# Layer 0 attention: key chunks in twos, key sums of two head pairs in four 32-column tiles, expert bias on GpSimd, the short arm laid out first

### What does this kernel compute?

```python
h = _layernorm(x) * (1 + ca) + sa
attn = softmax(einsum('bhid,bhjd->bhij', q, k) * SCALE)      # over the keys j
x = x + ga * (einsum('bhij,bhjd->bhid', attn, v) @ Wout + bout)
h = _layernorm(x) * (1 + cb) + sb
probs = softmax(h @ w_gate);  best = argmax(probs)           # top-1 of 8 experts
locations = cumsum(one_hot(best), axis=0) - 1                # over all tokens of all batches
kept = locations < 100
x = x + gb * (gate * kept) * (h @ w_expert + b_expert)
```

### Which lines change?

In layer 0 the list of steps is rewritten: `sc0` of chunks 0 and 1 stand together, then the `pv0` of chunks 2 and 3 of the pair before, then `sc0` of chunks 2 and 3, and the `pv0` of chunks 0 and 1. `PS` has room for two head pairs, and `z0` is done once per two pairs, with four matmuls that each fill a tile of 32 columns; the reciprocals and their transposes are regrouped to match, with `PS`, `zrow` and `rzb` as buffers of their own. The bias of the experts is no longer a one-row matmul on TensorE but two GpSimd operations ahead of the residual addition. The two arms of the branch change places in the program, and the last wait for the stores stands behind the branch. To make room, the layer-1 expert weights `ws` lie in the memory of layer 0's `w0`.

```diff
             for jc in range(NC):
-                add(k, "sc0", p, jc)
-                if jc:
-                    add(k, "sum0", p, jc)
-                elif prev[0] >= 0:
-                    add(prev[0], "pv0", prev[1], NC - 1)
...
-                if jc:
-                    add(k, "pv0", p, jc - 1)
...
-                if jc == 1 and prev[0] >= 0:
-                    add(prev[0], "z0", prev[1])
...
-                if jc in (1, 2):
-                    n = len(maxima) // 2
-                    steps.extend(maxima[n * (jc - 1):n * jc])
-                if jc == 3:
-                    steps.append(turned)
...
+            add(k, "sc0", p, 0)
+            add(k, "sc0", p, 1)
+            add(k, "sum0", p, 1)
+            steps.extend(maxima[:n])
+            if prev[0] >= 0:
+                add(prev[0], "pv0", prev[1], 2)
+                add(prev[0], "pv0", prev[1], 3)
+                if p % 2 == 0:
+                    add(prev[0], "z0", prev[1] // 2)
...
+            for jc in range(2):
                 if jc:
-                    add(k, "pv0", p, jc - 1)
...
+                    steps.extend(maxima[n:2 * n])
...
+            add(k, "sc0", p, 2)
+            add(k, "sc0", p, 3)
+            add(k, "sum0", p, 2)
+            add(k, "sum0", p, 3)
+            if prev[0] >= 0 and p % 2 == 0:
+                add(prev[0], "zt", prev[1] // 2)
+            steps.extend(maxima[2 * n:])
+            add(k, "pv0", p, 0)
+            add(k, "pv0", p, 1)
...
+            steps.append(turned)
+            if prev[0] >= 0 and p % 2 == 0:
+                add(prev[0], "rz0", prev[1] // 2)
+            project(k, p)
...
-            with eng.If(eng.value_load(flag[0:1, 0:1], min_val=0, max_val=1) > 0):
-                walk(LONG, LONG.steps[JOINED:])
+            with eng.If(eng.value_load(flag[0:1, 0:1], min_val=0, max_val=1) < 1):
+                walk(SHORT, SHORT.steps[JOINED:])
             with eng.Else():
                 for c, n in zip(chains, counts):
                     c.n = n
-                walk(SHORT, SHORT.steps[JOINED:])
+                walk(LONG, LONG.steps[JOINED:])
...
-                    if ph.last:
-                        sp.wait_ge(stored.sem, 16 + 32 * OWN)
...
+            sp.wait_ge(stored.sem, 16 + 32 * OWN)
...
+            def gate0(ph):
+
+                if ph.first:
+                    pool.wait_ge(s_small, 160)
+                pool.tensor_tensor(gbe, gates[:, ph.par, 1, :], be[:, :], ALU.mult).then_inc(pool_a.sem, pool_a.add())
+                pool.wait_ge(pool_a.sem, pool_a.n)
+                pool.wait_ge(y0_up.sem, y0_up.at(ph.path, ph.k))
+                pool.tensor_tensor(nrm[:, :, :], nrm[:, :, :], gbe.unsqueeze(1).broadcast_to([P, NC, D]), ALU.add
+                                   ).then_inc(yb_up.sem, 1)
...
-            def z0(ph, p):
+            def z0(ph, m):
                 t = ph.k
-                u = claim(ph, "z0", p)
-                pe.wait_ge(ps0_up.sem, ps0_up.at(ph.path, t, 3 * p + 2))
-                for h in range(2):
-                    i = mm(u[64 * h:64 * h + 64, 0, :], ones[:, 0:64], PS[:, h, :])
+                u = claim(ph, "z0", m)
+                pe.wait_ge(ps0_up.sem, ps0_up.at(ph.path, t, 6 * m + 5))
+                for a in range(2):
+                    for h in range(2):
+                        r = QR * (2 * a + h)
+                        i = mm(u[r:r + QR, 0, :], ones[:, 0:QR], PS[:, a, h, :])
                 i.then_inc(z0_ps.sem, 1)
...
-                    mm(u[:, 1, c * P:(c + 1) * P], ones[0:1, :], be[0:1, :], stop=False)
-                    i = mm(u[:, 1, c * P:(c + 1) * P], h32[:, c * P:(c + 1) * P], we[:, :], start=False)
+                    i = mm(u[:, 1, c * P:(c + 1) * P], h32[:, c * P:(c + 1) * P], we[:, :])
```

More of the change, by code:

```diff
@@ L24 @@
 PAIRS = H0 // 2
+HALVES = PAIRS // 2
 E0, CAP = 8, 100
@@ L69, in after0 @@
         between = {(1, 0): [("out0",), ("ln", 1)], (1, 1): [("lnb", 1)], (1, 2): [("ht", 1)], (1, 3): chosen,
-                   (2, 0): [("pos",)] if k >= first else [], (2, 1): [("full",)] if k == EARLY - 1 else []}
+                   (2, 0): [("pos",)] if k >= first else [("full",)] if k == EARLY - 1 else []}
         for s in between.get(at, ()):
@@ L104, in path_steps @@
             prev = (k, p - 1) if p else (k - 1, PAIRS - 1)
-            for jc in range(NC):
-                add(k, "sc0", p, jc)
-                if jc:
-                    add(k, "sum0", p, jc)
-                elif prev[0] >= 0:
-                    add(prev[0], "pv0", prev[1], NC - 1)
-                if p == jc == 0 and k:
-                    add(k, "v0", 0)
-                    add(k, "v0", 1)
-                if jc:
-                    add(k, "pv0", p, jc - 1)
-                if k == 0 and (p, jc) in ((1, 0), (2, 0)):
-                    add(0, "init", 2 + p)
-                if jc == 1 and prev[0] >= 0:
-                    add(prev[0], "z0", prev[1])
-                if jc == 1 and 0 < PAIRS * k + p <= E1:
-                    add(k, "expert", PAIRS * k + p - 1)
-                if jc in (1, 2):
-                    n = len(maxima) // 2
-                    steps.extend(maxima[n * (jc - 1):n * jc])
-                if jc == 3:
-                    steps.append(turned)
-                    if prev[0] >= 0:
-                        add(prev[0], "zt", prev[1])
-                    project(k, p)
+            n = len(maxima) // 4
@@ new lines, in path_steps @@
+            before = before0 if k < last else before1
+            nxt = k + 1 if k < last else first
+            add(k, "sc0", p, 0)
[7 more added lines that the diff above has]
+                    add(prev[0], "z0", prev[1] // 2)
+            if p == 0 and k:
+                add(k, "v0", 0)
+                add(k, "v0", 1)
@@ L130, in path_steps @@
+            if k == 0 and p in (1, 2):
+                add(0, "init", 2 + p)
+            if 0 < PAIRS * k + p <= E1:
+                add(k, "expert", PAIRS * k + p - 1)
+            for jc in range(2):
+                if jc:
+                    steps.extend(maxima[n:2 * n])
                 if k:
                     after0(k - 1, (p, jc))
[L132 to L137, removed]
+                before(nxt, (p, jc))
@@ new lines, in path_steps @@
+            add(k, "sc0", p, 2)
[7 more added lines that the diff above has]
+            add(k, "pv0", p, 1)
+            if k:
+                after0(k - 1, (p, 2))
+            before(nxt, (p, 2))
+            steps.append(turned)
+            if prev[0] >= 0 and p % 2 == 0:
+                add(prev[0], "rz0", prev[1] // 2)
@@ L138, in path_steps @@
+            project(k, p)
+            if k:
+                after0(k - 1, (p, 3))
+            before(nxt, (p, 3))
     groups = [(k, g) for k in range(first, total) for g in range(G)]
@@ L144, in path_steps @@
                 if n == jc == hp == 0:
-                    add(last, "pv0", PAIRS - 1, NC - 1)
+                    add(last, "pv0", PAIRS - 1, 2)
+                    add(last, "pv0", PAIRS - 1, 3)
+                    add(last, "z0", HALVES - 1)
                 elif jc == hp == 0:
@@ L157, in path_steps @@
                 if hp == 1:
[L158 to L161, removed]
+                    if n == 0 and jc in (1, 2):
+                        add(last, ("zt", "rz0")[jc - 1], HALVES - 1)
                     if n == 1:
@@ L304, in build_program @@
         we = sb("we", [P, D])
-        be = sb("be", [1, D])
+        be = sb("be", [P, D])
         w1 = sb("w1", [P, 2, 2, G, 3, QR], F32R)
@@ L345, in build_program @@
         Pt = sb("Pt", [P, NC, 2, S])
-        PS = sb("PS", [P, 2, S])
+        PS = sb("PS", [P, 2, 2, S])
+        zrow = sb("zrow", [P, S])
+        rzb = sb("rzb", [P, 2, S])
         oT = sb("oT", [P, PAIRS, S])
         att = sb("att", [P, NC, D])
-        rzs = sb("rzs", [P, S // QR])
+        rzs = sb("rzs", [P, 2, S // QR])
         nm0 = sb("nm0", [P, NC, P])
@@ L365, in build_program @@
         acc = sb("acc", [P, NC, D])
-        ws = sb("ws", [P, 2, 2, 2, FF // 2], F32R)
+        ws = (w0[:, :, :].rearrange("p a n -> p (a n)")[:, 0:4 * FF]
+              .rearrange("p (a b k m) -> p a b k m", a=2, b=2, k=2))
         V1 = V[:, :, :].rearrange("p c (h m) -> p c h m", h=H1)
@@ L375, in build_program @@
         pairs_out = [hs[:, 0, :], hs[:, 1, :], oT[:, 2, :], oT[:, 3, :], oT[:, 0, :], oT[:, 1, :]]
-        rz0 = th[:, 0, :]
-        rzb = th[:, 1, :]
+        rz0 = th[:, :, :]
         zt = acc[:, :, :].rearrange("p c d -> p (c d)")
@@ L380, in build_program @@
         gbo = hs[:, 2, 2 * P:3 * P]
+        gbe = hs[:, 2, 3 * P:4 * P]
         half = att
-        vt = PS[:, 0, :].rearrange("p (c d) -> p c d", c=NC)
-        gbeta = PS[:, 1, 0:D]
-        tv = [PS[:, 1, (1 + i) * D:(2 + i) * D] for i in range(2)]
+        vt = PS[:, 0, 0, :].rearrange("p (c d) -> p c d", c=NC)
+        gbeta = PS[:, 0, 1, 0:D]
+        tv = [PS[:, 0, 1, (1 + i) * D:(2 + i) * D] for i in range(2)]
         fTs = [fT, hT]
```

(65 more changed lines are left out.)

### Where does the old version spend its time?

How to read it: one execution, slowest core, us unless ns; L and a number is a source line. 1 busy time by engine, 2 the same in 40 slices (tenths; PEclk the granted TensorE clock), 3 DMA queues, 4 the chain that set the end, 5 groups by cost and what they waited for, 6 DMA issues and landing times.

```text
span 613.0 us, 8757 instructions; the slowest of 8 cores (608.7 to 613.0 us)
## 1 busy us (share of the span) xinstructions
PE 562.5 (92%) x3180; PEld 357.2 (58%) x3180; DVE 376.9 (61%) x689; ACT 336.6 (55%) x500; POOL 264.8 (43%) x218
## 2 busy tenths in 40 slices
PE   6799999999999899988899898798999997989996
PEld 6544456545644456444455445355667776878885
DVE  3557856785678265776674765774653376555555
ACT  4356665656565444536553556375566554556553
POOL 3156743674366235455201012404333444556664
PEclk7899999999999898899997899899999997999999
DMA  7109530000000000000000000000000000000000
GB/s 185 56 2 252 172 93 1 1 18 0 2 2 1 5 1 1 0 1 2 1 2 1 0 1 1 1 2 1 0 1 1 2 0 2 0 18 1 2 1 18
DMA packets 11028, 12.99 MB, mean 21 GB/s; under 512 B 1345, under 2 KB 8802, under 8 KB 10978
## 3 DMA queue, kind: packets, MB, share of 16 engines
q1 hardware_dynamic: 10978, 12.34, 7.4%
HBM read 11.79 MB, written 0.55 MB: 20 GB/s over the span
## 4 chain that ended last, share of the span: by engine, by line
PE 67%; DVE 18%; ACT 7%; issue 5%; POOL 1%; DMA 1%; SPq 0%; POOLq 0%; DVEq 0%; ACTq 0%
PE ring L1318 40%; PE O L1318 13%; PE Y L1318 10%; DVE nm L1190 3%; DVE nm L1063 3%; PE Y L1414 1%; DVE st L1024 1%; ACT nrm L826 1%; ACT th L945 1%; DVE th L1266 1%; DMA Pt<-wmod 1%; PE ring L1589 1%; DVE qk L1057 1%; DVE acc L1288 1%; DVE oT L1083 1%
## 5 line engine op out<-in xcount | busy, mean ns | idle before, releaser
L786 POOL TENSOR_TENSOR hs<-hs,th 128x512 f32<-128x512 f32 x64 | 92.6, 1447 | 107.3 <-DVE th L1266 107.3
L1318 PE MATMUL O<-Pt,V 128*64 128x512 f32 (+1 forms) x512 | 105.3, 620 | 0.2 <-ACT Pt L851 0.2
L1190 DVE TENSOR_REDUCE nm<-ring 128x2 f32<-128x1024 f32 x64 | 76.8, 1220 | 36.8 <-PE ring L1318 36.6
L851 ACT ACTIVATE Pt<-ring 128x1024 f32<-128x1024 f32 x64 | 65.4, 1023 | 62.1 <-PE ring L1318 60.6
L1063 DVE TENSOR_REDUCE nm<-ring 128x2 f32<-128x1024 f32 x64 | 75.2, 1219 | 31.8 <-PE ring L1318 31.7
L1266 DVE SCALAR_TENSOR_TENSOR th<-th,ring 128x512 f32<-128x512 f32 x64 | 44.0, 687 | 80.8 <-ACT th L945 80.8
L1318 PE MATMUL ring<-qk 64*128 64x512 f32 x512 | 83.7, 436 | 6.5 <-DVE qk L1057 2.8
L914 ACT ACTIVATE Pt<-ring 128x1024 f32<-128x1024 f32 x64 | 65.2, 1024 | 40.2 <-PE ring L1318 40.2
L744 POOL TENSOR_TENSOR PS<-PS,Pt 128x1024 f32<-128x1024 f32 x32 | 76.3, 2385 | 17.2 <-ACT Pt L851 16.2
L942 ACT ACTIVATE hs<-ring 128x512 f32<-128x512 f32 x64 | 38.2, 597 | 71.9 <-PE ring L1318 71.9
L1318 PEld LDWEIGHTS ring<-qk 64*128 64x128 f32 x512 | 44.2, 189 | 54.0 <-issue 29.0
(11 more groups left out here) (195 smaller groups left out, 797.7 us busy)
## 6 DMA issues: line engine op xcount, KB each, us to landing
wgu<-wgu SPq DMA_DIRECT2D x8, 512.0 KB, 10.6
wd<-wd SPq DMA_DIRECT2D x8, 256.0 KB, 10.4
biasd<-tabx SPq DMA_DIRECT2D x1, 2048.0 KB, 12.5
xin<-x SPq DMA_DIRECT2D x4, 256.0 KB, 2.8
Pt<-wqkv SPq DMA_DIRECT2D x1, 768.0 KB, 7.4
Pt<-wmod SPq DMA_DIRECT2D x2, 256.0 KB, 5.2
out<-acc SPq DMA_DIRECT2D x4, 128.0 KB, 1.8
wgate<-wmod SPq DMA_DIRECT2D x2, 128.0 KB, 7.2
```

The costliest lines, as they stand in the source:

```text
L786: pool.tensor_tensor(hs[:, turn(ph, n), :], hs[:, turn(ph, n), :], th[:, n % 2, :], ALU.mult).then_inc(hs_up.sem, 1)
L851: act.activation(Pt[:, jc, :, :], unit(ph, "sc0", p, jc)[:, :, :], EXP, scale=SCALE0).then_inc(p0_up.sem, 1)
L1190: dve.tensor_reduce(nm1[:, g % 2, 2 * half:2 * half + 2, h], unit(ph, "max1", g, k)[:, :, :], X, ALU.max, negate=True).then_inc(max1_up.se ...
L1318: return pe.matmul(o, lhsT, rhs, start=start, stop=stop, **k)
```

### How long did it take before?

| | us |
|---|---|
| median of 3 runs | 614.92 (614.28 to 615.61) |
| profiled execution, its own time | 614.75 |
| its span, slowest core (3) | 613.0 |
| spans of the 8 cores | 608.7 to 613.0 |
| TensorE matmuls busy | 562.5 (92%) |
| VectorE busy | 376.9 (61%) |
| ScalarE busy | 336.6 (55%) |
| GpSimd busy | 264.8 (43%) |
| chain that ended last | TensorE 67%, VectorE 18%, ScalarE 7%, issue 5% |

### What was expected?

The prediction took TensorE to bound layer 0 and summed its terms as 8 + 8 + 4 + 2 + 2 - 6 = 18 us saved, or 597 us. The range was 589 to 608 us, with a chance of 0.93 for faster.

### Faster or slower?

The edit cost 5.8% of the run time.

The changed kernel took 651.12 us (median; 649.26 the lowest) against 615.26 us: a ratio of 1.0577, 95% interval 1.0557 to 1.0598. It is slower by about 35.5 us. In some executions the cores of one die ran slower, before and after alike, and the ratios here rest on the others alone, so they can differ a little from the quotient of the two medians.

The account below looks back on a forecast made before the run.

Parts of the forecast that it names:

- TensorE bounds layer 0, so what leaves its queue leaves the time: Layer 0, 25 to 268 us: TensorE's largest repeated wait sums to only 2.2 us, so work removed from it shortens the time.
- Key sums for 8 us: Layer 0, TensorE: `z0` for two head pairs costs what one did, so 8 of 16 go free, about 8 us saved.
- a little: VectorE in layer 0: the eight short reciprocals were said to add a little time, with no number given.
- Fewer turns between tile shapes for 8 us: Layer 0 scores and products in twos: half of 64 tile-shape turns at 0.27 us fall away, about 8 us saved.
- 6 us given back: Layer 0: late last two maxima, tied by the ring of three to the exponentials, cost 6 us over some 12 pairs.
- Expert bias and branch for 4 + 2 + 2 us: Experts and branch: bias matmuls gone 3.8 us, clock holding behind them 2 us, short arm next in line 2 us saved.
- The way to slower: Layer 0: scores meet full ring units, TensorE waits 1.3 us more in 16 pairs, clock drops; near 618 us, chance 0.04 slower.

### Why was the prediction wrong?

**The main cause.** Two of the change's parts make TensorE, which was fed almost without a gap in layer 0, wait for VectorE and ScalarE. One is the new order (scores of two key chunks, then products of two, with the steps between them moved), the other the key sums of two head pairs done at once. Each does so by itself: with the new order of steps alone the kernel before went from 614.35 to 649.95 us (ratio 1.0591), and with the sums regrouped for two head pairs, in the old order, it took 4.67% more than without that regrouping (633.3 us against 605.4 us, ratios 1.0304 and 0.9837), some 29 us. Together they cost less than their sum: the whole change, at 1.0577, stands 7.4% or 46 us above the kernel that has only its bias and branch parts, against 36 + 29 us for the two one by one. That they delay the same steps would explain it; it was not tested. And the order alone has a cost that the whole change lacks: 9 of the 13 multiplications of 128x512 on VectorE from 25 to 268 us took 2.3 to 2.8 us instead of 0.69 us. The other two parts gave 10 us back, which leaves 36 us of loss.

**"TensorE bounds layer 0, so what leaves its queue leaves the time": true of the kernel before, not of the changed one.** Matmuls did leave the queue, and TensorE's became 9.9 us shorter in all (562.5 to 552.6 us), but its idle time grew by 44.4 us (50.5 to 94.9 us). Even the busy time gained nothing from the new order and sums: with bias and branch alone it is 549.4 us, and the mean granted clock of the profiled core is 0.976 there and 0.956 in the changed kernel. A bound engine stays the bound only as long as the others keep up, and they kept up before because of how the steps were interleaved.

**Key sums for 8 us: the matmuls were right, the rest of the step was missing.** Eight instructions in four 32-column tiles took 1.06 us, about what one pair's sums in two tiles took (1.03 us), and all of them together went from 16.5 to 8.5 us. What follows the sums is what cost. One reciprocal of 128x16 per pair (0.25 us) became eight of 32x16 for two pairs, 2.05 us in a row ahead of the last two maxima: a quarter of the partitions is no quarter of the time. The prediction saw them and wrote "a little", without a number; with two of 128x16 in place of the eight, which leaves out the copying of the sums to the other partitions, the kernel was 10.4 us faster in the new order and 14.7 us in the old one. The transpose and the two multiplications, spread over two pairs before, now come in one block. In the old order it lasted 5.2 us ahead of four reductions of the row maxima, and TensorE waited 4.47 us; with the reciprocals shortened, 14.0 us of the 28.7 us that the regrouped sums cost in the old order still remained, and the block was as long. That the block accounts for them is read from the trace and was not tried by itself.

Part of that block is contention with GpSimd: in the kernel with the old order and the regrouped sums the two multiplications took 4.01 us, from 141.49 to 145.50 us, where one takes 0.69 us when GpSimd does not add beside it. The second of them began at 142.7 us and took 2.82 us, and GpSimd's addition of a key chunk ran from 142.15 to 144.94 us. The kernel before already had 1.77 or 1.78 us for one of the four multiplications of each of the first three batches, so not all of it came with the change. The Trainium skill, "SBUF — State Buffer", section "Who interferes with whom", says that a VectorE instruction with two SBUF inputs contends with a GpSimd instruction that reads SBUF, and that the port pair they share is an exclusive lock. The trace agrees: the second multiplication ended 0.56 us after that addition, as if most of it had run only then.

**Fewer turns between tile shapes for 8 us: right on TensorE, and outweighed.** Scores and products of two chunks took 3.81 us together instead of 2 x 2.03 us, about 0.25 us less, and in stretches that compare better 3.90 us instead of 2 x 2.13 us, 0.36 us less. Over 32 such twos that is an estimate of 8 to 12 us. The Trainium skill, "TensorEngine Tiling (Array Packing)", section "Key Properties", says that a change of tiling mode drains TensorE. The rows show that a change costs time, though not the drain itself: in the changed kernel six score matmuls took 0.80 us to the next start behind matmuls of another tile shape (126.64 to 127.44 us), and 0.68 us behind scores (127.68 to 128.36 us). But with this order alone the kernel lost 36 us.

**"6 us given back": this is the term that failed.** It stood for the waits that the late maxima and the ring of three PSUM units would cause, and it named the right path, all four maxima before their transposition ("the turn") and the tie to the exponentials, at a small part of its size. Measured are 46 us over the kernel with bias and branch alone, with the savings of sums and order already inside, and 36 us for the order alone. The 6 us were said to be scaled from the longest wait of the old order, 0.7 us, over 12 pairs, which makes 8.4 us and not 6; but the larger fault is the source: a wait in the old order says how much slack is short there, not how much slack the new order takes away. The trace shows three places where it is taken:
- In the second head pair of a batch, output projection, residual and LayerNorm of the batch before used to have a chunk of scores and a product more behind them. Now the scores for the third maximum wait 1.96 us and those for the fourth 2.33 us, and the granted clock is 0.50 for the next 5 us, so eight product matmuls take 3.68 us instead of 1.94. Moving this group by a single slot gave 11.8 us.
- The maxima of one pair share a ring of three units with the scores. The fourth needs the unit that the exponential of chunk 2 sets free, and the products of chunks 0 and 1, which need neither, stand behind it. TensorE's waits for exponentials ahead of scores sum to 11.0 us, from almost none.
- The transposes behind a LayerNorm (of the batch before in the second pair, of the next batch in the third) and the turn of the maxima use the same side unit of PSUM. A chunk of scores and a product stood between them before; now they are neighbours, and the turn waits 7.7 us in six places.

Moving steps did not mend the order cheaply: the short reciprocals, the attention's end one slot later and the next batch's normalisation and transposes one slot earlier together gave 19.0 us, where the first two one by one gave 10.4 and 11.8 us. How much of the order's 36 us a full rearrangement could win back is open.

**Expert bias and branch for 4 + 2 + 2 us: right, a little small.** Alone the two took the kernel from 616.17 to 605.40 us, ratio 0.9837, about 10 us; how it divides between them was not timed. Behind the experts' matmuls the granted clock was 0.54 for ten us before and 1.00 without the one-row matmuls of the bias. At the branch TensorE idled 2.81 us and then took 1.65 us for six score matmuls; with the short arm next in line it did not wait, and they took 0.98 us. The Trainium skill, "Runtime: NRT & Kernel Launch", section "Instruction fetch mechanics", says that a taken branch out of the prefetched pages has to fetch its target first; the trace agrees so far as the wait went when the taken arm was moved next to the branch.

**The way to slower was named, with a chance of 0.04.** "Scores two chunks at a time meet full units of the ring, TensorE waits 1.3 us more per pair and its clock drops" is what the order does. It put 1.3 us on each of 16 pairs, 21 us, on top of the 6 us and against 8 us saved, so 19 us for the order where the order alone measured 36 us; and it was priced as unlikely although no row stands behind its 1.3 us. It could have been read: walking the ring through one pair of the new list shows the fourth maximum behind the exponential of chunk 2, and the second pair's row of VectorE work behind the output projection.

### What carries over to other kernels?

When one engine is over 90% busy because the others just keep ahead of it, count a reordering by slack, not by matmuls removed: for every wait in the new list, ask what frees the unit or feeds the step, which other work stands before that in the other engine's queue, and how long the first engine is busy in between. Grouping small steps of a side engine into one burst can cost as much as adding work, if something the main engine needs stands behind the burst: with the short reciprocals in the old order VectorE was busy 374.7 us, no more than the 377.2 us with the sums of each pair by themselves, and the kernel still took 14 us longer. And time the parts of a combined change apart: here two of them were worth 10 us and were hidden under a loss of 46 us.

### What did the hardware show that was not expected?

- A reciprocal on 32 partitions and 16 elements took 0.244 us, one on 128 partitions and 16 elements 0.254 us. Eight small ones cost 2.05 us.
- After TensorE waited 1.96 and 2.33 us with 0.50 us of matmuls in between, its granted clock was 0.50 for the next 5 us, so 4.29 us of waiting cost 1.74 us more on the eight products alone.
- Two multiplications of 128x512 on VectorE took 4.01 us beside GpSimd's additions, against 0.69 us for one without them, while GpSimd's addition of 128x1024 took 2.79 us instead of 2.38.
- With the new order of steps alone, 9 of 13 such multiplications took 2.3 to 2.8 us, though the instructions were the same as before.
